# The seventh clamp of each batch on ScalarE, as a Relu, with the floor kept in the bias of the Ln

## Chip, cores and metric

One core of a Trainium2 chip runs the kernel. The metric is the device time in microseconds (us) of one execution, the median of several runs. Engines are named as in the profile: PE (TensorE), DVE (VectorE), ACT (ScalarE), POOL (GpSimd), and SP (SyncE), which issues most of the DMAs.

## The reference

Sixteen batches of 256 tokens of width 128 go through one layer: attention with 16 heads of width 8, whose weights are an inverse power of the distance between query and key, a layer norm, a matmul in eight-bit steps, and a second layer norm.

```python
def _shepards_mha(Q, K, V):
    q2 = jnp.sum(Q * Q, axis=-1, keepdims=True)
    k2 = jnp.sum(K * K, axis=-1, keepdims=True)
    sq = q2 + jnp.swapaxes(k2, -1, -2) - 2.0 * jnp.einsum('bhqd,bhkd->bhqk', Q, K)
    dist = jnp.sqrt(jnp.maximum(sq, 0.0))
    W = (SHEP_EPS + dist) ** (-SHEP_P)              # SHEP_EPS 1e-4, SHEP_P 2
    W = W / (SHEP_EPS + jnp.sum(W, axis=-1, keepdims=True))
    return jnp.einsum('bhqk,bhkd->bhqd', W, V)
# O = gate * attention;  A = X + O @ W_out.T + b_out
# x = layernorm(x + A);  x = layernorm(x + int8_matmul(x, rhs))
```

## The kernel before

**Groups and steps.** Two batches make a group (GB = 2), so there are eight groups. The engines run through eight steps s = 0 to 7, each with its own hand-written order of instructions. In step s, four groups are in work at once. The distances of group s are computed (PE) and clamped (DVE) into the buffer `wts[s % 2]`. The weights of group s-1 are made from its clamped distances (ACT and POOL). The values of group s-2 are weighed with them, and the result is divided by the sum and gated. The output projection and both layer norms of group s-3 are done. Beside that, the inputs of group s+1 are normalised, projected and split. Steps 0 and 1 have an order of their own (`fill`); steps 2 to 7 (`step`) are the steady ones. Step 2 has no group s-3 yet, and step 7 has no next group to project. After step 7 there is a tail for the last groups.

**Pairs.** A batch has 16 heads; two heads make a pair, 128 partitions by 1024 elements in PSUM, in one of two buffers `sq_ps`. Pairs are numbered 0 to 7 in a batch; the seventh is pair 6. PE computes a pair with four matmuls (line 740), once the pair two places earlier has been taken out of its buffer. DVE takes it out with `clamp` (line 993), max(distance, 2^-72), into `wts`, and counts it in `sq_ok`.

**Weights.** Four pairs are a unit, 128x4096. For each of the four units of group s-1, ACT computes Ln (line 575) as soon as the unit's pairs are counted, and later Sigmoid (line 580) of half its negative plus a constant, which gives eps / (eps + distance). Ln and Sigmoid need different tables, so ACT does four Ln and then four Sigmoid in a step, each with a table load ahead of the first. POOL squares each unit in two halves, "squares" below (line 471): four of them (Sigmoids 0 and 1), then the last part of batch 1's split (`split_third`, line 476), then four more (Sigmoids 2 and 3). In step 7 VectorE takes two of the squares (chunks 3 and 7) itself, behind its last clamps (line 1075). In the tail, ACT, DVE and POOL share the squares of the last group.

**The split.** The projections of a batch are split into three bf16 parts: ACT copies them out (lines 545 to 547, `qk_evict`), DVE subtracts and rounds (lines 960, 964, 968), and line 974 (DVE, batch 0) or 476 (POOL, batch 1) makes the third. Then SP sends the parts to DRAM and reads them back as the operands `qop` and `kop` of the next step's distances.

**The norms.** The reciprocal square root of a layer norm is made on DVE from an integer seed (lines 1033 and 1034) and two refinements (`cubic`, lines 1040 to 1043; `newton`, 1047 to 1049), on tiles of 128x4. This happens twice in a step: after pair 2 of batch 0 (the first seed) and after pair 2 of batch 1 (the second seed). `normalise_out` on ACT (line 552) is the last operation of a group and waits for line 1063 on DVE.

**The order around the change.** All waits are written by hand, and each engine runs its instructions strictly in order. VectorE, batch 0: clamps 0 to 5 with the first seed between them, `gate` (999 to 1009), the split's 960, quantise (1086, 1089), 964, **clamp 6**, 968, `clip` (1093), clamp 7, 1100, 974. Batch 1: 1106, clamps 0 to 3 with the second seed after clamp 2 and the refinements after clamp 3, 960, clamps 4 and 5, `gate`, 964, 968, **clamps 6** and 7. ScalarE in a step: the next inputs' normalise, Ln 0 to 2, copies out of PSUM (`xnT`, `avs`), Ln 3, `qk_evict` of batch 0, Sigmoid 0, batch 0's values, Sigmoid 1, `xnT`, Sigmoid 2, `avs` (line 293), `qk_evict` of batch 1, Sigmoid 3, `normalise_out`, batch 1's values. In the tail VectorE's square of chunk 1 of the last group (line 1075) waits for that group's first Sigmoid, as POOL's squares do.

Of the kernel before, what the change touches and what calls it, by code (L numbers as in the profile page):

```python
# [30 lines left out]
ACT = mybir.ActivationFunctionType  # L31
# [6 lines left out]
GB = 2  # L38
NG = NB // GB
# [8 lines left out]
PAIRS = H // 2  # L48
PAIR = 2 * TT * T
UNIT = 4 * PAIR  # L50
UNITS = GB * PAIRS * PAIR // UNIT
UPB = UNITS // GB
# [10 lines left out]
LN_SCALE = 2.0 ** 8  # L63
# [10 lines left out]
FILL = 2  # L74
# [6 lines left out]
def attention_block(nc, X, W_in, b_in, W_out, b_out, rhs, out):  # L81
# [7 lines left out]
    with ctx:  # L89
# [6 lines left out]
        def sem(name):  # L96
            return ctx.enter_context(nc.semaphore(name))
# [137 lines left out]
        op_in, op_half = [sem(f"op_in{b}") for b in range(GB)], sem("op_half")  # L235

        sq_mm, sq_ok, ln_ok, sig_ok = sem("sq_mm"), sem("sq_ok"), sem("ln_ok"), sem("sig_ok")
        w_pool, w_dve, w_act = sem("w_pool"), sem("w_dve"), sem("w_act")

        LAST = {w_pool: (0, 2, 4), w_dve: (1, 3), w_act: (5, 6, 7)}  # L240
# [277 lines left out]
        def _(act):  # L518
# [51 lines left out]
                nc.scalar.activation(a, a, ACT.Square).then_inc(w_act, 1)  # L570

            def ln(t, w, n):
                act.wait_ge(sq_ok, t * (GB * PAIRS) + 4 * (n + 1))
                a = w[:, n * UNIT:(n + 1) * UNIT]
                nc.scalar.activation(a, a, ACT.Ln, scale=LN_SCALE).then_inc(ln_ok, 1)  # L575

            def sig(t, w, n):
                act.wait_ge(ln_ok, t * UNITS + n + 1)
# [28 lines left out]
            def step(s, u, k, half):  # L607
                p, e, a, f = has_p(k), has_e(k), has_a(k), has_f(k)
                t, w = s - 1, wts[1 - u]
                if p:  # L610
                    normalise(s + 1, 0)
                    normalise(s + 1, 1)
                if e:
                    ln(t, w, 0)
                    ln(t, w, 1)
                    ln(t, w, 2)
                if p:
                    evict_xT(act, by_scalar, s + 1, 0)
                    load_next_x(s + 1, 0, None if k is None else k + 1)
                if a and k != 2:  # L620
                    evict_sums(act, by_scalar, s - 2, 0, A_MAIN[0])
                if e:
                    ln(t, w, 3)
                if p:
                    qk_evict(s + 1, 0)
                if e:
                    sig(t, w, 0)
                if p and k != 2:
                    evict_vg(act, by_scalar, s + 1, 0)
                if e:  # L630
                    sig(t, w, 1)
                if p:
                    evict_xT(act, by_scalar, s + 1, 1)
                    load_next_x(s + 1, 1, None if k is None else k + 1)
                if e:
                    sig(t, w, 2)
                if a and k != 2:
                    evict_sums(act, by_scalar, s - 2, 1, A_MAIN[1])
                if p:
                    qk_evict(s + 1, 1)  # L640
                if e:
                    sig(t, w, 3)
                if f:
                    normalise_out(s - 3, F_MAIN[1 - u], s - 2)
                if p and k != 2:
                    evict_vg(act, by_scalar, s + 1, 1)
# [44 lines left out]
        def _(pe):  # L691
# [32 lines left out]
            def distances(t, b, p0, p1):  # L724
                for p in range(p0, p1):
                    i = t * (GB * PAIRS) + b * PAIRS + p
                    if isinstance(t, int) and t == 0 and b == 0:
                        if p == 0:
                            pe.wait_ge(op_half, 16 * READS)
                        if p == PAIRS // 2:  # L730
                            pe.wait_ge(op_in[b], 16 * READS)
                    elif p == 0:
                        pe.wait_ge(op_in[b], 16 * READS * (t + 1))
                    if not (isinstance(i, int) and i < 2):
                        pe.wait_ge(sq_ok, i - 1)
                    for hh in range(2):
                        h = 2 * p + hh
                        for n in range(TT):
                            c = (hh * TT + n) * T
                            last = nc.tensor.matmul(sq_ps[p % 2][:, c:c + T],  # L740
                                                    kop[b][:, h * T + n * PART:h * T + (n + 1) * PART],
                                                    qop[b][:, h * T:(h + 1) * T], start=True, stop=True)
                    last.then_inc(sq_mm, 1)
# [5 lines left out]
            def weigh(t, u, b, half, c0, c1, w):  # L749

                g = t * GB + b
                if c0 == 0:
                    if b == 0:
                        pe.wait_ge(vg_in[u], 16 * half)
                    if w is A_LAST[GB - 1]:
                        pe.wait_ge(sq_ok, NG * GB * PAIRS)
                    elif is_first(g):
                        pe.wait_ge(av_zero, 1)
                    else:
                        pe.wait_ge(o_ok, g)  # L760
# [173 lines left out]
        def _(dve):  # L934
# [177 lines left out]
            def clamps(t, u, b, p0, p1, first=False):  # L1112
                for p in range(p0, p1):
                    clamp(t, u, b, p, first)
# [21 lines left out]
            def step(s, u, k, half):  # L1136
# [38 lines left out]
                    quantise(s - 3, w)  # L1175
                if p:
                    part = split_squares(s + 1, 0)
                clamps(s, u, 0, 6, 7)
                if p:
                    after(part)  # L1180
                    part = split_second(s + 1, 0)
# [45 lines left out]
                if p:  # L1227
                    after(part)
                    split_second(s + 1, 1)
                clamps(s, u, 1, 6, 8)  # L1230
                if k == NG - 1:
                    square(k - 1, 3)
                    square(k - 1, 7)
# [188 lines left out]
```

## Time and profile before

| what | value |
|---|---|
| median of 3 runs | 471.91 us (471.59 to 472.09) |
| the profiled execution's own time | 470.46 us |
| its span, first to last instruction | 468.7 us |
| mean granted TensorE clock | 0.796 of full speed |
| step 5, start of its distances to those of step 6 | 249.77 to 303.67 us |

How to read it: the profile is one execution. A busy time counts an instruction from its start to its end, whatever it does in between. The time line lists each engine's instructions in order, and in square brackets the idle time ahead of one and what ended it. Steps 3 to 7 begin in this execution at about 146, 196, 250, 304 and 357 us, and the tail at about 404.

### The profile page before, as it was taken

To read this page: it belongs to the slowest core of one execution; us is meant where nothing else is said; L and a number is where in the kernel's file an instruction comes from. 1 tells how busy PE (TensorE), PEld (TensorE's weight loads), DVE (VectorE), ACT (ScalarE), POOL (GpSimd) and SP (SyncE) were. 2 spreads that over 40 slices of the span, in tenths; PEclk is the share of its full clock that TensorE was granted. 3 is DMA by queue.
4 is the path that set the end of the run, shared out by engine and by line. 5 is a ranking of instruction groups with operands and counts; after the bars stand their busy time and mean duration, and the time that the engine had idled before them with its cause. 6 is when DMAs were issued, how large, how long until landed. Compare 5 with 4: busy or idle time off the path is not lost.

```text
span 468.7 us, 5891 instructions
## 1 busy us (share of the span) xinstructions
PE 320.1 (68%) x2152; PEld 169.9 (36%) x2152; DVE 398.0 (85%) x804; ACT 330.9 (71%) x263; POOL 242.0 (52%) x80
## 2 busy tenths in 40 slices
PE   1676877398785777948578857688489454866951
PEld 0233333134444433424245423354245222433530
DVE  5694788996994999898995999879998999978486
ACT  2235478679998678977499575987499944997713
POOL 5200014929589366582919467390938796019000
PEclk9999999559896868777596677977688669695975
DMA  7167558277586506670086503871077700200001
GB/s 220 49 199 194 162 134 217 80 212 204 130 200 183 152 0 187 187 180 14 23 204 202 140 0 103 198 206 49 2 188 200 178 0 1 72 22 2 22 2 45
DMA packets 48307, 55.84 MB, mean 119 GB/s; under 512 B 2257, under 2 KB 39893, under 8 KB 45398
## 3 DMA queue, kind: packets, MB, share of 16 engines
q1 hardware_dynamic: 43942, 53.36, 42.3%
q10 hardware_dynamic: 4336, 2.10, 1.7%
q8 instruction: 17, 0.28, 0.3%
q14 instruction: 12, 0.10, 0.1%
HBM read 36.31 MB, written 19.14 MB: 118 GB/s over the span
## 4 chain that ended last, share of the span: by engine, by line
DVE 49%; PE 21%; DMA 16%; SPq 6%; issue 5%; ACT 2%; ACTq 0%; DVEq 0%
DVE wts L993 12%; DMA kop<-parts 11%; DMA parts<-parts_sb 5%; SPq L367 4%; PE sq_ps L740 4%; DVE parts_sb L968 4%; DVE rest L964 3%; DVE small L1034 3%; PE av_ps L776 3%; PE fm L803 3%; DVE parts_sb L974 3%; PE pm L709 2%; PE fm L804 2%; DVE small L1033 2%; DVE fm L1100 2%
## 5 line engine op out<-in xcount | busy, mean ns | idle before, releaser
L471 POOL TENSOR_TENSOR wts<-wts 128x2048 f32<-128x2048 f32 x54 | 202.7, 3783 | 62.2 <-ACT wts L580 62.2
L993 DVE TENSOR_SCALAR wts<-sq_ps 128x1024 f32<-128x1024 f32 x128 | 152.4, 1215 | 22.5 <-PE sq_ps L740 22.5
L740 PE MATMUL sq_ps<-qop,kop 120*128 120x256 bf16 x512 | 100.5, 343 | 80.0 <-DVE wts L993 56.9
L575 ACT ACTIVATE wts<-wts 128x4096 f32<-128x4096 f32 x32 | 114.1, 3608 | 4.3 <-DVE wts L993 4.1
L580 ACT ACTIVATE wts<-wts 128x4096 f32<-128x4096 f32 x32 | 115.2, 3618 | 0.3
L740 PEld LDWEIGHTS sq_ps<-qop,kop 120*128 120x128 bf16 x512 | 51.6, 116 | 123.1 <-DVE wts L993 66.2
L776 PE MATMUL av_ps<-wts,vg 128*9 128x256 f32 x960 | 77.5, 481 | 7.1 <-DVE o L1009 7.0
L476 POOL TENSOR_TENSOR parts_sb<-rest,parts_sb 128x1024 bf16<-128x1024 f32 x7 | 15.0, 2137 | 102.2 <-DVE parts_sb L968 102.2
L776 PEld LDWEIGHTS av_ps<-wts,vg 128*9 128x9 f32 x960 | 27.6, 108 | 49.2 <-issue 28.2
L545 ACT ACTIVATE parts_sb<-pm 128x512 bf16<-128x512 f32 x16 | 9.5, 594 | 34.7 <-PE pm L710 23.9
L720 PE MATMUL pm<-w_vg,xnT 128*128 128x256 f32 x64 | 27.6, 521 | 9.2 <-DVE rest L960 9.2
L709 PE MATMUL pm<-xnT,w_qk 128*128 128x256 f32 x64 | 28.6, 539 | 2.2 <-DMA bias<-wts 1.8
L293 ACT ACTIVATE xnT<-pm 128x256 f32<-128x256 f32 x16 | 6.0, 377 | 31.4 <-PE pm L693 31.3
L515 POOL TENSOR_TENSOR wts<-wts 128x2048 f32<-128x2048 f32 x3 | 14.8, 4964 | 22.9 <-ACT wts L580 22.9
L1017 DVE BATCH_NORM_STATS2 small<-fm 128x6 f32<-128x128 f32 x28 | 6.2, 285 | 20.7 <-PE fm L805 20.7
L968 DVE CAST parts_sb<-rest 128x1024 bf16<-128x1024 f32 x16 | 23.4, 1462 | 0.3
L293 ACT ACTIVATE avs<-av_ps 128x1024 f32<-128x1024 f32 x11 | 11.2, 1015 | 16.7 <-PE av_ps L776 16.7
L964 DVE TENSOR_TENSOR rest<-rest,parts_sb 128x512 f32<-128x512 f32 x16 | 22.7, 1421 | 0.0
L693 PE MATMUL av_ps<-ident,avs 128*128 128x128 f32 x120 | 20.4, 326 | 0.7 <-DVE avs L296 0.7
L974 DVE TENSOR_TENSOR parts_sb<-rest,parts_sb 128x1024 bf16<-128x1024 f32 x9 | 20.6, 2284 | 0.1
L720 PEld LDWEIGHTS pm<-w_vg,xnT 128*128 128x128 f32 x64 | 11.8, 231 | 16.8 <-issue 8.4
L693 PEld LDWEIGHTS av_ps<-ident,avs 128*128 128x128 f32 x120 | 16.9, 169 | 2.1 <-DVE avs L296 0.9
(157 smaller groups left out, 449.9 us busy)
## 6 DMA issues: line engine op xcount, KB each, us to landing
parts<-parts_sb SPq DMA_DIRECT2D x16, 768.0 KB, 4.2
kop<-parts SPq DMA_DIRECT2D x60, 192.0 KB
qop<-parts SPq DMA_DIRECT2D x15, 576.0 KB
vg<-vg_stage SPq DMA_DIRECT2D x16, 272.0 KB, 4.5
vg<-vg SPq DMA_DIRECT2D x8, 544.0 KB, 9.5
qop<-parts SPq DMA_DIRECT2D x15, 192.0 KB
xres<-in_L_attn_X SPq DMA_DIRECT2D x8, 256.0 KB, 9.2
xin<-in_L_attn_X ACTq DMA_DIRECT2D x14, 128.0 KB, 3.6
```

The lines of the kernel that those rows point to most:

```text
L471: nc.gpsimd.tensor_tensor(a, a, a, ALU.mult).then_inc(w_pool, n)
L575: nc.scalar.activation(a, a, ACT.Ln, scale=LN_SCALE).then_inc(ln_ok, 1)
L580: nc.scalar.activation(a, a, ACT.Sigmoid, scale=-0.5, bias=SIG_BIAS).then_inc(sig_ok, 1)
L693: return nc.tensor.transpose(dst, src, idn)
L709: nc.tensor.matmul(a, w_qk[:, side, :], xnT[:, :], start=True, stop=False)
L720: nc.tensor.matmul(a, xnT[:, n * PART:(n + 1) * PART], wv, start=True, stop=False)
L740: last = nc.tensor.matmul(sq_ps[p % 2][:, c:c + T], kop[b][:, h * T + n * PART:h * T + (n + 1) * PART], qop[b][:, h * T:(h + 1) * T], star ...
L776: last = nc.tensor.matmul(w.av[32 * j:32 * j + VW, c, :], vg[u][:, b * TT + kt, h * VW:(h + 1) * VW], wts[u][:, at:at + T], start=(kt == 0 ...
L964: return mark(nc.vector.tensor_tensor(rest[:, :, 1, :], rest[:, :, 1, :], parts[:, :, 1, 0, :], ALU.subtract))
L968: last = nc.vector.tensor_copy(parts[:, :, :, 1, :], rest[:, :, :, :])
L974: nc.vector.tensor_tensor(parts[:, :, :, 2, :], rest[:, :, :, :], parts[:, :, :, 1, :], ALU.subtract).then_inc(split_ok, 1)
L993: nc.vector.tensor_scalar(wts[u][:, at:at + PAIR], sq_ps[p % 2][:, :], SQ_FLOOR, None, ALU.max).then_inc(sq_ok, 1)
```

## The change

In steps 2 to 7 clamp 6 of each batch moves from VectorE to ScalarE. It becomes a Relu from PSUM into `wts`, counted in a semaphore of its own, `sq_act`. ScalarE runs it right after `qk_evict` of the same batch number, so batch 0's stands ahead of the Sigmoid table load and Sigmoid 0, and batch 1's ahead of Sigmoid 3. A Relu leaves a floor of 0 and not of 2^-72, so every Ln gets the bias 2^-72 times its scale. Whoever waits for pairs (ScalarE's Ln, TensorE's distances, the last weighing) now waits for both semaphores, each with its share of the count.

```diff
+        sq_act = sem("sq_act")
+        BY_SCALAR = (6, PAIRS + 6)
+        def scalar_pairs(i):
+            t, p = divmod(i, GB * PAIRS)
+            return max(t - FILL, 0) * len(BY_SCALAR) + (sum(c < p for c in BY_SCALAR) if t >= FILL else 0)
+        def wait_evicted(eng, pairs):
+            eng.wait_ge(sq_ok, pairs - scalar_pairs(pairs))
+            if scalar_pairs(pairs):
+                eng.wait_ge(sq_act, scalar_pairs(pairs))
...
             def ln(t, w, n):
-                act.wait_ge(sq_ok, t * (GB * PAIRS) + 4 * (n + 1))
+                wait_evicted(act, t * (GB * PAIRS) + 4 * (n + 1))
                 a = w[:, n * UNIT:(n + 1) * UNIT]
-                nc.scalar.activation(a, a, ACT.Ln, scale=LN_SCALE).then_inc(ln_ok, 1)
+                nc.scalar.activation(a, a, ACT.Ln, scale=LN_SCALE, bias=SQ_FLOOR * LN_SCALE).then_inc(ln_ok, 1)
+            def clamp(s, u, b):
+                i = s * (GB * PAIRS) + b * PAIRS + 6
+                act.wait_ge(av_mm, ((s - 2) * GB + b) * UPB + 2)
+                act.wait_ge(sq_mm, i + 1)
+                at = (b * PAIRS + 6) * PAIR
+                nc.scalar.activation(wts[u][:, at:at + PAIR], sq_ps[0][:, :], ACT.Relu).then_inc(sq_act, 1)
...
                 if p:
                     qk_evict(s + 1, 0)
+                clamp(s, u, 0)
                 if e:
                     sig(t, w, 0)
...
                 if p:
                     qk_evict(s + 1, 1)
+                clamp(s, u, 1)
                 if e:
                     sig(t, w, 3)
...
                     if not (isinstance(i, int) and i < 2):
-                        pe.wait_ge(sq_ok, i - 1)
+                        wait_evicted(pe, i - 1)
...
                     part = split_squares(s + 1, 0)
-                clamps(s, u, 0, 6, 7)
                 if p:
                     after(part)
                     part = split_second(s + 1, 0)
...
                     split_second(s + 1, 1)
-                clamps(s, u, 1, 6, 8)
+                clamps(s, u, 1, 7, 8)
```

## Rows read from the trace of the kernel before

**Rows 1.** The page: busy time, share of the span and instructions of each engine.

```profile
PE 320.1 (68%) x2152; PEld 169.9 (36%) x2152; DVE 398.0 (85%) x804; ACT 330.9 (71%) x263; POOL 242.0 (52%) x80
```

**Rows 2.** The page: the chain that ended last, shares by engine.

```profile
DVE 49%; PE 21%; DMA 16%; SPq 6%; issue 5%; ACT 2%; ACTq 0%; DVEq 0%
```

**Rows 3.** The tile `rest`: line, engine, operation, count: ns least/median/most, first and last start.

```profile
L964 DVE TENSOR_TENSOR rest<-rest,parts_sb x16: 680/682/3951, 18.8 to 352.3; 128x512 f32<-128x512 f32 x16
L968 DVE CAST parts_sb<-rest x16: 676/694/3974, 19.6 to 353.0; 128x1024 bf16<-128x1024 f32 x16
L974 DVE TENSOR_TENSOR parts_sb<-rest,parts_sb x9: 1224/2119/4503, 20.3 to 338.1; 128x1024 bf16<-128x1024 f32 x9
```

**Rows 4.** Timeline of VectorE, steps 5 and 7, tail: start us, us, what.

```profile
259.32 3.52 DVE L1034 TENSOR_SCALAR small<-small 128x4 int32<-128x4 int32 x1
...
274.37 3.95 DVE L964 TENSOR_TENSOR rest<-rest,parts_sb 128x512 f32<-128x512 f32 x1
...
279.37 2.95 DVE L968 CAST parts_sb<-rest 128x1024 bf16<-128x1024 f32 x1
...
284.74 2.12 DVE L974 TENSOR_TENSOR parts_sb<-rest,parts_sb 128x1024 bf16<-128x1024 f32 x1
...
291.81 0.16 DVE L1033 TENSOR_SCALAR small<-small 128x4 f32<-128x4 f32 x1
292.00 0.17 DVE L1034 TENSOR_SCALAR small<-small 128x4 int32<-128x4 int32 x1
...
393.32 3.48 DVE L1043 SCALAR_TENSOR_TENSOR small<-small 128x4 f32<-128x4 f32 x1
...
397.51 2.36 DVE L993 TENSOR_SCALAR wts<-sq_ps 128x1024 f32<-128x1024 f32 x2
...
422.37 3.11 DVE L1075 TENSOR_TENSOR wts<-wts 128x2048 f32<-128x2048 f32 x1
```

**Rows 5.** Timeline of GpSimd, steps 5 and 7, tail (a row holds several squares).

```profile
248.55 14.28 POOL L471 TENSOR_TENSOR wts<-wts 128x2048 f32<-128x2048 f32 x4
274.17 16.15 POOL L471 TENSOR_TENSOR wts<-wts 128x2048 f32<-128x2048 f32 x4 [11.35 <-ACT wts L580]
...
373.12 17.83 POOL L471 TENSOR_TENSOR wts<-wts 128x2048 f32<-128x2048 f32 x5 [2.93 <-ACT wts L580]
...
419.74 14.81 POOL L515 TENSOR_TENSOR wts<-wts 128x2048 f32<-128x2048 f32 x3 [22.95 <-ACT wts L580]
```

**Rows 6.** Groups by line: count, busy us, mean ns, idle before and releaser.

```profile
L993 DVE TENSOR_SCALAR wts<-sq_ps 128x1024 f32<-128x1024 f32 x128 | 152.4, 1215 | 22.5 <-PE sq_ps L740 22.5
...
L293 ACT ACTIVATE avs<-av_ps 128x1024 f32<-128x1024 f32 x11 | 11.2, 1015 | 16.7 <-PE av_ps L776 16.7
...
L580 ACT ACT_TABLE_LOAD x8 | 10.3, 1283 | 0.2
```

**Rows 7.** Timeline of ScalarE, steps 5 and 7 and the tail.

```profile
261.53 1.02 ACT L293 ACTIVATE avs<-av_ps 128x1024 f32<-128x1024 f32 x1 [3.47 <-PE av_ps L776]
...
270.47 3.62 ACT L580 ACTIVATE wts<-wts 128x4096 f32<-128x4096 f32 x1
...
292.90 3.63 ACT L580 ACTIVATE wts<-wts 128x4096 f32<-128x4096 f32 x1
...
397.62 1.65 ACT L552 ACTIVATE z<-z,small 128x128 f32<-128x128 f32 x4 [4.58 <-DVE small L1063]
...
400.58 14.14 ACT L575 ACTIVATE wts<-wts 128x4096 f32<-128x4096 f32 x4
...
416.04 10.63 ACT L580 ACTIVATE wts<-wts 128x4096 f32<-128x4096 f32 x3
```

**Rows 8.** Timeline of TensorE, matmuls of distances in steps 5 and 7.

```profile
269.24 1.91 PE L740 MATMUL sq_ps<-qop,kop 120*128 120x256 bf16 x8
...
372.00 1.03 PE L740 MATMUL sq_ps<-qop,kop 120*128 120x256 bf16 x4 [1.41 <-DVE wts L993]
...
398.79 2.17 PE L740 MATMUL sq_ps<-qop,kop 120*128 120x256 bf16 x8 [5.30 <-DVE wts L993]
```

More of the change, by code:

```diff
@@ L755, in weigh @@
                     if w is A_LAST[GB - 1]:
-                        pe.wait_ge(sq_ok, NG * GB * PAIRS)
+                        wait_evicted(pe, NG * GB * PAIRS)
                     elif is_first(g):
```

## Prediction

> **What bounds the kernel now.** I read the busy times first [rows 1]: VectorE (DVE) is busiest, 398.0 of 468.7 us, ScalarE (ACT) has 330.9, GpSimd (POOL) 242.0. So moving a DVE instruction to ACT looks right at first sight. The chain that ended last [rows 2] agrees in the large: 49% DVE, only 2% ACT. But a busy VectorE isn't a computing VectorE here. In the tile view of `rest` [rows 3] the same three instructions of the split have minima of 0.68, 0.68 and 1.22 us and maxima of 3.95, 3.97 and 4.50. The DVE timeline of step 5 (s = 5) shows when [rows 4]: the 128x4 instruction of line 1034 starts at 259.32 and takes 3.52 us, to 262.84; line 964 takes 3.95, line 968 2.95, line 974 2.12. POOL's timeline [rows 5] has four squares from 248.55 for 14.28 us, to 262.83, which is where line 1034 came free, and four more from 274.17 to 290.32, over all three stalled split instructions. So a DVE instruction that works from SBUF waits until POOL's running square (3.57 us) has ended, and the next square then goes ahead of the next such DVE instruction; clamps, which read PSUM, do not wait. Line 1034 takes 0.17 when nothing holds it (292.00), so in step 5 this costs 3.35 + 3.27 + 2.27 + 0.90 = 9.8 us, all booked as DVE work. POOL's squares are released by ACT's Sigmoids (line 580), and these are what the change moves.
>
> **What leaves and what comes.** Twelve clamps leave VectorE (steps 2 to 7, batch 0 and 1). One takes 1.215 us by its group [rows 6], some 1.13 from start to start when two run together (2.36 for two, [rows 4]): 12 x 1.13 = 13.6 us is the most that VectorE can give up as work. Twelve Relu come to ScalarE; none is in the trace, the nearest row is its Copy of the same 128x1024 f32 from PSUM, 1.015 us [rows 6]. Bounds 0.92 (overlapped with the next) and 1.22 (DVE's time); I take 1.02, so 12.2 us.
>
> The Trainium skill, "ScalarE: Activation LUTs", Rules for kernel authors, speaks against the move: relu and max belong on VectorE. For this tile the rows say otherwise, 1.015 us on ScalarE and 1.215 on VectorE; by the page's rule the Relu would be the dearer of the two, at most 12 x 0.2 us on ScalarE.
>
> **Batch 0's Relu, step 5.** Before, ScalarE runs the first Sigmoid 270.47 to 274.09, with its table load of 1.283 right ahead [rows 6, 7]; POOL starts at 274.17. Now the Relu sits ahead of the table load and needs pair 6: the eight matmuls of pairs 6 and 7 run 269.24 to 271.15 [rows 8], so pair 6 is there at about 270.2. Relu to 271.3, table to 272.6, Sigmoid to 276.2, POOL from 276.3: 2.1 us later. VectorE meanwhile runs free: line 964 from 274.37 in 0.68, no clamp, line 968 in 0.69, to 275.8; from the end of 968 to the start of 974 were 2.42 us (282.32 to 284.74), so 974 is ready at 278.2, not 284.74. There POOL's first square is in the way until 279.9: 974 ends at 281.1, not 286.86. So **5.8 us are gained** in the middle of the step, and batch 0's parts leave that much earlier. But from there line 1033 is reached after the same 4.95 us (286.86 to 291.81), at 286.1. POOL's other squares run 281.1 to 284.6, to 288.2 and, after 1033 has slipped in, to 291.9: line 1034 ends at about 292.1. Before, POOL was done by then and 1034 ended at 292.00 + 0.17 = 292.17. **The whole gain is given back to the second seed.** What decides this half is the first Sigmoid's end plus four squares, and the Sigmoid is now later.
>
> **The first half of each step** doesn't yield much either: the seed of line 1034 ends with POOL's fourth square (262.84 against 262.83), and the squares start when split_third of batch 1 has run, which the change doesn't move. If VectorE gets there earlier it stalls longer. At best, 1034 slips in one square earlier and only line 1040 waits for the last: 0.9 us. I take 0.4 for steps 5 and 6, nothing for steps 2 to 4 (in step 2 batch 1's split waits for ScalarE's Square, which is itself behind the later Sigmoids): 0.8 us, bounds 0 and 3.
>
> **Batch 1's Relu** is the costly one. It stands ahead of the fourth Sigmoid, which in step 5 ran at 292.90 [rows 7], before pair 6 of batch 1 exists (that pair needs clamp 4, which is behind the whole second seed on VectorE). ScalarE now waits for it, with the Sigmoid, normalise_out, the eviction of batch 1's values, the next normalise, the Ln table and three Ln queued behind. In steps 2 to 6 ScalarE has idle time for most of that (in step 5 it waited 3.47 us for the weighted sums after its three Ln [rows 7]), so I cost it at nothing there; without that cover every us of it would delay batch 0's weighted sums and with them the step. The output's store, which SP takes in order ahead of the next step's parts of batch 1, waits for the later normalise_out too; those parts are needed only in the middle of the step.
>
> In **step 7** it is on the path. Before: the fourth Sigmoid was done by about 393.1, ScalarE sat 4.58 us idle for VectorE and ran normalise_out at 397.62, and the four Ln of the last group from 400.58 [rows 7]. Now: pair 6 of batch 1 is the first half of the eight slow matmuls from 398.79 (2.17 us, [rows 8]), there at 399.85. Does that move? Relu 0 of step 7 waits for its own pair 6 (372.00 to 373.03, [rows 8]), so the Sigmoid ends about 379.0 less the 0.8 gained, POOL starts at 378.3, not 373.12, and five squares of 17.83 us [rows 5] end at 396.2 to 396.6. Before, line 1043 was stalled to 396.80 [rows 4] by the sixth. VectorE's seed is let go at the same moment, so pair 6 stays at 399.85; bounds 3.0 earlier (gains of all steps) and 2.0 later.
>
> Then Relu 1.02, Sigmoid 3.62, normalise_out 1.65 and the table 1.28 [rows 6, 7], with 0.1 of gaps: the Ln start at 407.5, **6.9 us later**, and the first Sigmoid of the last group ends not at 416.04 + 3.62 = 419.66 but at 426.6. On this hang POOL's last squares (419.74, [rows 5]) and VectorE's square of line 1075 at 422.37, which is on the chain to the end. That square took 3.11 us, until 425.41 after gaps, as POOL's square had begun ahead of it [rows 4, 5]. Of the 6.9 us, then, some come back: VectorE arrives first, starts at once and needs 2.25 (it came 22.5 us after pair 6, now some 2.7 later, as its own square of chunk 7 hangs on the fourth Sigmoid and on the POOL square that this releases: 25.2, against 26.8 for the Sigmoid): 428.9 against 425.4, 3.5 later. POOL's second chunk comes behind it, which the weighing of batch 0 feels with 0.3 to 1.5; I take 0.7.
>
> **Small parts.** The bias of the Ln: Sigmoid has one, and three take 10.63 us, 3.54 each, where four Ln take 14.14, 3.54 each [rows 7]; so 0. A second wait ahead of 96 pairs on TensorE and of the Ln: no row prices it; 0 to 0.05 each, hidden where the engine waits anyway, so 0.
>
> **Sum** on the profiled execution: 470.46 (span 468.7 and 1.76 around it) + 3.5 + 0.7 = 474.7. The median of the runs is 1.45 higher (471.91), so **476.1 us**.
>
> **Rivals.**
> (a) *The stalls go for good.* If POOL's squares did not re-form around the second seed, the 5.8 us would survive in steps 4, 5 and 6, pair 6 of step 7 would come 17.4 us earlier, and less the 4.2 of the tail the kernel would take 476.1 - 17.4 = 458.7 us. It decides in VectorE's second seed, and the sign turns from the point at which pair 6 of step 7 comes over 5.1 us earlier, less than a third of this. For it: lines 964 to 974 really were stalled 6.4 us a step. Against it: four squares follow the Sigmoid in any case, and 1034 shows that the seed waits for the last [rows 4, 5]. 0.12.
> (b) *It is hidden.* Gains of 3.3 to 5.1 us until pair 6 cancel the tail: within 0.9 us of 471.9. 0.13.
> (c) *POOL first in the tail.* If POOL's square beats VectorE's after the last group's first Sigmoid, line 1075 waits another 3.6: 479.7. 0.12. The rows have POOL 0.08 us behind a Sigmoid (274.09 to 274.17) but no VectorE instruction released by the same one. By the Trainium skill, "SBUF — State Buffer", Who interferes with whom, the shared port is given to whichever engine issues first, for a whole instruction; the stalls above agree, and by that rule this case hangs on who reacts first.
> (d) *The Relu switches tables.* Two more loads of 1.283 us per Relu, half of them on the path: 12 x 1.28 = 15 us, 491. Against it: Copy and Square already stand between Ln and Sigmoid, and there are eight loads of line 580 for eight groups [rows 6]. 0.02.
>
> **How the numbers follow.** Forecast 0.61, (a) 0.12, (b) 0.13, (c) 0.12, (d) 0.02. A change of 0.2% (0.9 us) is about what can be told from none here: faster is (a), 0.12; same (b), 0.13; slower the rest, 0.75. The forecast's own bounds are 476.1 less 3.0 and plus 2.0 + 0.8: 473.1 to 478.9. To hold 8 in 10 the range takes in (b) below and most of (c) above: 470.5 to 481.0.
>
> **What would show it.** Right: in step 5 line 964 and 968 at 0.7 us, parts some 5 us earlier, and line 1034 of the second half at 3 us or more; the second Relu idle before it for several us on TensorE's pair; the Ln of the last group 5 to 8 us after pair 6 of step 7, and VectorE waiting for ScalarE ahead of line 1075. Wrong: second seeds at 0.17 us, steps shorter than 52 us, or ScalarE idle again ahead of its last normalise_out.

## The result: 2% slower, over twice the move that was forecast

The kernel before has a median of 472.0 us in this comparison, the changed one 481.74 (478.23 to 482.88): ratio **1.0192 [1.0136, 1.0248]**. The forecast was 476.1 with a range of 470.5 to 481.0. The sign was right; the loss is 9.7 us, not 4.2, and the time lies above the range. Here and below a ratio, with its 95% interval, is taken from the fast runs of both kernels in one comparison (those within 1.5% of the kernel's fastest) and a median from all of them, so the quotient of two medians can differ from the ratio beside them.

The page of the changed kernel: busy times, and the chain that ended last (shares by engine).

```profile
PE 316.9 (66%) x2152; PEld 172.1 (36%) x2152; DVE 404.7 (84%) x792; ACT 340.2 (71%) x275; POOL 238.5 (50%) x80
...
DVE 40%; PE 22%; issue 12%; DMA 10%; ACT 10%; SPq 4%; ACTq 0%; DVEq 0%
```

Against [rows 1] VectorE has twelve instructions fewer and is busy 6.7 us longer. Against [rows 2] the chain has 10% of ScalarE where there were 2. The groups by line say why (count, busy us, mean ns, idle ahead and its releaser).

```profile
L597 ACT ACTIVATE wts<-sq_ps 128x1024 f32<-128x1024 f32 x12 | 12.3, 1023 | 62.1 <-PE sq_ps L764 62.0
...
L1058 DVE TENSOR_SCALAR small<-small 128x4 int32<-128x4 int32 x11 | 35.4, 3218 | 0.4
...
L602 ACT ACT_TABLE_LOAD x8 | 10.3, 1283 | 0.2
```

Line 597 is the Relu: 1.023 us each, but 62 us of ScalarE's idle time stand ahead of the twelve, all of it waiting for TensorE's pair, and nearly all of it ahead of batch 1's six. Line 1058 (1034 before) is the seed on 128x4 elements, now 3.2 us in the mean. The table loads are still eight, as in [rows 6].

For orientation by stage I take three marks: the start of POOL's split_third in steps 2 and 6 (142.69 and 358.63; before 140.37 and 353.82), and the start of its first square in the tail (433.75; before 419.74). The view of windows cut at these marks, first of the changed kernel, then of the one before (length, busy time of PE, PEld, DVE, ACT and POOL with the number of instructions, granted clock, DMA share, GB/s).

```profile
142.69:358.63 215.94, 148.37 (x1044) 84.80 (x1048) 193.52 (x349) 164.95 (x136) 126.52 (x37) 0.77 0.46 121
358.63:433.75 75.12, 46.58 (x399) 25.37 (x392) 64.85 (x121) 61.49 (x34) 37.80 (x11) 0.72 0.24 65
433.75:481.10 47.35, 23.66 (x224) 14.24 (x222) 35.25 (x123) 24.92 (x27) 14.81 (x3) 0.73 0.06 17
```

```profile
140.37:353.82 213.45, 152.43 (x1060) 83.88 (x1052) 189.36 (x357) 163.06 (x133) 129.64 (x36) 0.77 0.47 125
353.82:419.74 65.92, 44.03 (x392) 23.15 (x384) 60.43 (x121) 52.79 (x23) 37.80 (x12) 0.77 0.29 76
419.74:468.70 48.96, 26.51 (x224) 15.74 (x224) 35.21 (x127) 25.03 (x27) 14.81 (x3) 0.69 0.06 17
```

Four steady steps: +2.5 us. Step 7: **+9.2**. The tail: -1.6. Another 2.3 came ahead of the first mark. So the loss has a place, step 7, and the three engines say together what happens there. ScalarE's timeline, steps 5 to 7 and the tail (start, us, what, idle ahead):

```profile
274.84 1.02 ACT L597 ACTIVATE wts<-sq_ps 128x1024 f32<-128x1024 f32 x1
...
277.18 3.62 ACT L602 ACTIVATE wts<-wts 128x4096 f32<-128x4096 f32 x1
...
302.73 1.02 ACT L597 ACTIVATE wts<-sq_ps 128x1024 f32<-128x1024 f32 x1 [11.15 <-PE sq_ps L764]
...
356.94 1.02 ACT L597 ACTIVATE wts<-sq_ps 128x1024 f32<-128x1024 f32 x1 [11.36 <-PE sq_ps L764]
...
379.85 1.01 ACT L597 ACTIVATE wts<-sq_ps 128x1024 f32<-128x1024 f32 x1
380.88 1.28 ACT L602 ACT_TABLE_LOAD   x1
382.17 10.63 ACT L602 ACTIVATE wts<-wts 128x4096 f32<-128x4096 f32 x3
...
407.23 1.02 ACT L597 ACTIVATE wts<-sq_ps 128x1024 f32<-128x1024 f32 x1 [13.51 <-PE sq_ps L764]
408.15 3.61 ACT L602 ACTIVATE wts<-wts 128x4096 f32<-128x4096 f32 x1
411.65 1.64 ACT L566 ACTIVATE z<-z,small 128x128 f32<-128x128 f32 x4
413.31 1.28 ACT L589 ACT_TABLE_LOAD   x1
414.60 14.14 ACT L589 ACTIVATE wts<-wts 128x4096 f32<-128x4096 f32 x4
```

POOL's timeline, steps 5 and 7 and the tail:

```profile
280.87 15.26 POOL L485 TENSOR_TENSOR wts<-wts 128x2048 f32<-128x2048 f32 x4 [14.28 <-ACT wts L602]
...
385.87 17.83 POOL L485 TENSOR_TENSOR wts<-wts 128x2048 f32<-128x2048 f32 x5 [10.87 <-ACT wts L602]
411.90 3.60 POOL L485 TENSOR_TENSOR wts<-wts 128x2048 f32<-128x2048 f32 x1 [8.21 <-ACT wts L602]
433.75 14.81 POOL L529 TENSOR_TENSOR wts<-wts 128x2048 f32<-128x2048 f32 x3 [18.25 <-ACT wts L602]
```

VectorE's timeline, steps 5 and 7 and the tail:

```profile
278.81 0.68 DVE L988 TENSOR_TENSOR rest<-rest,parts_sb 128x512 f32<-128x512 f32 x1
279.53 0.69 DVE L992 CAST parts_sb<-rest 128x1024 bf16<-128x1024 f32 x1
...
292.63 3.52 DVE L1058 TENSOR_SCALAR small<-small 128x4 int32<-128x4 int32 x1
...
393.09 3.52 DVE L1058 TENSOR_SCALAR small<-small 128x4 int32<-128x4 int32 x1
...
397.66 2.50 DVE L1064 TENSOR_TENSOR small<-small 128x4 f32<-128x4 f32 x1
400.19 3.52 DVE L1065 TENSOR_TENSOR small<-small 128x4 f32<-128x4 f32 x1
...
433.47 1.21 DVE L310 COPY avs<-av_ps 128x1024 f32<-128x1024 f32 x1
...
434.93 4.57 DVE L1099 TENSOR_TENSOR wts<-wts 128x2048 f32<-128x2048 f32 x1
```

TensorE's timeline in step 7, pairs 6 and 7 of batch 0 and then of batch 1:

```profile
378.26 1.91 PE L764 MATMUL sq_ps<-qop,kop 120*128 120x256 bf16 x8
...
406.10 2.17 PE L764 MATMUL sq_ps<-qop,kop 120*128 120x256 bf16 x8 [7.34 <-DVE wts L1017]
```

In step 5 the split is free (0.68 and 0.69 where [rows 4] have 3.95 and 2.95) and the second seed stalls in its place. In step 7, POOL's five squares start at 385.87 instead of 373.12 [rows 5] and end at 403.70. Three small instructions of the second seed now stand behind them, each of which takes 0.15 to 0.17 us when free, and VectorE comes free with POOL's fifth square at 403.71; before, five squares were over by 390.95, and only the sixth held up one seed instruction [rows 4]. Pair 6 of batch 1 is ready at 407.2. Then comes Relu 1, and 7.37 us behind its start the four Ln of the last group. Why the squares start late shows in ScalarE's lines: from step 6's Relu 1 at 356.94 to step 7's first Sigmoid at 382.17 it has no idle time at all. Relu 0 of step 7 runs at 379.85, 0.6 us after its own pair is there (about 379.2, the first half of the eight matmuls from 378.26).

### The profile page after: what moved, and what is told of

It reads as the page before. It is cut to its first block, busy times and chain, and to the rows that moved or that the text cites. A ratio compares the mean times of both kernels' runs of the same rounds, so it can differ in the third digit from the quotient of the medians.

```text
span 481.1 us, 6003 instructions
## 1 busy us (share of the span) xinstructions
PE 316.9 (66%) x2152; PEld 172.1 (36%) x2152; DVE 404.7 (84%) x792; ACT 340.2 (71%) x275; POOL 238.5 (50%) x80
## 4 chain that ended last, share of the span: by engine, by line
DVE 40%; PE 22%; issue 12%; DMA 10%; ACT 10%; SPq 4%; ACTq 0%; DVEq 0%
DVE wts L1017 9%; DVE small L1058 5%; DMA kop<-parts 5%; DMA parts<-parts_sb 5%; ACT wts L589 4%; PE av_ps L800 4%; PE pm L744 3%; PE pm L733 3%; PE sq_ps L764 3%; DVE small L1057 2%; SPq L381 2%; PE av_ps L717 2%; PE fm L827 2%; DVE rest L988 2%; DVE parts_sb L992 2%
## 5 line engine op out<-in xcount | busy, mean ns | idle before, releaser
L485 POOL TENSOR_TENSOR wts<-wts 128x2048 f32<-128x2048 f32 x54 | 199.1, 3717 | 90.3 <-ACT wts L602 90.3
L1017 DVE TENSOR_SCALAR wts<-sq_ps 128x1024 f32<-128x1024 f32 x116 | 138.4, 1214 | 21.8 <-PE sq_ps L764 21.8
L800 PE MATMUL av_ps<-wts,vg 128*9 128x256 f32 x960 | 67.9, 435 | 5.1 <-DVE o L1033 5.1
L597 ACT ACTIVATE wts<-sq_ps 128x1024 f32<-128x1024 f32 x12 | 12.3, 1023 | 62.1 <-PE sq_ps L764 62.0
L800 PEld LDWEIGHTS av_ps<-wts,vg 128*9 128x9 f32 x960 | 25.7, 100 | 41.0 <-issue 18.4
L744 PE MATMUL pm<-w_vg,xnT 128*128 128x256 f32 x64 | 31.1, 579 | 7.4 <-DVE rest L984 7.3
L1058 DVE TENSOR_SCALAR small<-small 128x4 int32<-128x4 int32 x11 | 35.4, 3218 | 0.4
L717 PE MATMUL av_ps<-ident,avs 128*128 128x128 f32 x120 | 23.9, 365 | 3.9 <-ACT avs L307 3.2
L529 POOL TENSOR_TENSOR wts<-wts 128x2048 f32<-128x2048 f32 x3 | 14.8, 4964 | 18.2 <-ACT wts L602 18.2
L717 PEld LDWEIGHTS av_ps<-ident,avs 128*128 128x128 f32 x120 | 20.0, 193 | 6.3 <-ACT avs L307 3.9
L733 PEld LDWEIGHTS pm<-xnT,w_qk 128*128 128x128 f32 x64 | 13.6, 263 | 20.4 <-ACT xnT L307 15.4
L827 PE MATMUL fm<-xres,ident 128*128 128x128 f32 x56 | 15.3, 361 | 4.2 <-DVE o L310 4.1
```

Of the source, the lines that this page charges most:

```text
L485: nc.gpsimd.tensor_tensor(a, a, a, ALU.mult).then_inc(w_pool, n)
L717: return nc.tensor.transpose(dst, src, idn)
L733: nc.tensor.matmul(a, w_qk[:, side, :], xnT[:, :], start=True, stop=False)
L744: nc.tensor.matmul(a, xnT[:, n * PART:(n + 1) * PART], wv, start=True, stop=False)
L800: last = nc.tensor.matmul(w.av[32 * j:32 * j + VW, c, :], vg[u][:, b * TT + kt, h * VW:(h + 1) * VW], wts[u][:, at:at + T], start=(kt == 0 ...
L827: nc.tensor.matmul(a, ident[:, :], w.x[:, n, :], start=True, stop=False)
```

## The experiments

Two theories went into the first runs. *Order*: the loss comes from Relus that stand in ScalarE's order ahead of Sigmoids before their pair exists. *Count*: each Relu costs the same (9.7 us for 12), wherever it stands. A third reading, that TensorE's lower granted clock (0.757 against 0.796 over the span) is the cause, is looked at on the way; in the steady steps it is 0.77 in both kernels, and it falls (0.72 against 0.77) in step 7, where TensorE waits (busy 46.58 of 75.12 us, before 44.03 of 65.92). Of the changed kernel's four runs the shortest, 478.23 us, has the lowest clock, 0.756, so the clock doesn't order them.

**One batch's Relu alone.** The edit for batch 0; for batch 1 it is the mirror image, with `(PAIRS + 6,)` and batch 0's clamp 6 back on VectorE. In this diff and those below three dots mark lines left out; where only ScalarE's lines are shown, the counts in `scalar_pairs` and VectorE's `clamps` change to match.

```diff
-        BY_SCALAR = (6, PAIRS + 6)
+        BY_SCALAR = (6,)
...
-                clamp(s, u, 1)
...
-                clamps(s, u, 1, 7, 8)
+                clamps(s, u, 1, 6, 8)
```

> Only the seventh clamp of batch 0 is a Relu; that of batch 1 stays on VectorE. Theory (order): a Relu costs by what is queued behind it on ScalarE, not by its own microsecond. Ahead of Sigmoid 0 it delays POOL's squares by some 2 us, VectorE's split runs unstalled and the second seed stalls instead, so a step stays at 54 us; in step 7 the fourth Sigmoid is early as before and the last Ln start with VectorE's second seed: 472 to 475 us, and in the trace the second line 1034-like instruction (128x4 int32) at 3 us or more in steps 4 to 6. Rival (count): every Relu costs the same with its waits, 9.8 / 12 = 0.8 us: 476.9. Rival (clock): the loss is TensorE's lower granted clock: 481 at 0.76, or no loss at 0.80.

> Only the seventh clamp of batch 1 is a Relu; that of batch 0 stays on VectorE. Order: the Relu waits some 10 us for its pair with Sigmoid 3 behind it; in steps 3 to 6 ScalarE's copies and projections of the next step come 1 us or so late at most, in step 7 pair 6 stays near 400 us and the last Ln start 7 us later, of which 3.5 to 7 stay: 476 to 480 us, first split instructions stalled as before. Count: 476.9. Clock: 481 at 0.76 or 472 at 0.80.

Measured against the kernel before, run beside it: batch 0's alone 470.48 us, **0.9952 [0.9901, 1.0003]**; batch 1's alone 478.80, **1.0144 [1.0098, 1.0191]**. Six Relus each, so a price per Relu is out. Batch 0's alone came out below the 472 to 475 us that I gave, not clear of the kernel before; and of its signs in the trace only step 5 showed the second seed at 3.52 us, while in steps 4 and 6 it took 0.17 and the split stalled as before (its cast, line 991 here, 3.97 us).

**Batch 1's Relu one place later**, behind the fourth Sigmoid.

```diff
-                clamp(s, u, 1)
                 if e:
                     sig(t, w, 3)
+                clamp(s, u, 1)
                 if f:
                     normalise_out(s - 3, F_MAIN[1 - u], s - 2)
```

> Both Relu, but batch 1's stands behind Sigmoid 3, ahead of normalise_out. Order: Sigmoid 3 (3.6 us) no longer waits, so ScalarE reaches the next Ln 3.6 us earlier in each step, TensorE's projection no longer waits for the copy xnT, and the last Ln start 3.6 us earlier: 474 to 478 us, against 481.7 with the Relu ahead. Count: as the change, 481.7. Clock: 481.7.

Measured: 468.29, **0.9896 [0.9796, 0.9996]**, better than I expected. The same twelve Relus, batch 1's in each step moved past one instruction, and the loss of 1.9% is gone. With four runs and an interval that reaches 0.9996, that it is faster than the kernel before is hardly shown.

**No Relus in step 7.**

```diff
...
-                clamp(s, u, 0)
+                if k < NG - 1:
+                    clamp(s, u, 0)
...
-                clamp(s, u, 1)
+                if k < NG - 1:
+                    clamp(s, u, 1)
...
```

> Both Relu in steps 2 to 6; in step 7 both clamps are VectorE's again. Order: step 7 begins 4 to 5 us later than before, as in the change, but the fourth Sigmoid and the last Ln are then released by VectorE as before, so the 6.6 us of the tail and the 2.6 of step 7 are gone: 474 to 477 us. Count: 10 Relu, 480.1. Clock: 481.

Measured: 476.92, **1.0133 [1.0086, 1.0181]**, at the upper end for order. Its step 7 still took 71.1 us without any Relu in it. ScalarE's timeline shows the reason, first of this kernel, then of the one before:

```profile
353.67 1.02 ACT L597 ACTIVATE wts<-sq_ps 128x1024 f32<-128x1024 f32 x1 [10.10 <-PE sq_ps L766]
354.59 3.61 ACT L602 ACTIVATE wts<-wts 128x4096 f32<-128x4096 f32 x1
...
377.99 10.63 ACT L602 ACTIVATE wts<-wts 128x4096 f32<-128x4096 f32 x3
```

```profile
346.00 3.63 ACT L580 ACTIVATE wts<-wts 128x4096 f32<-128x4096 f32 x1
...
369.42 10.63 ACT L580 ACTIVATE wts<-wts 128x4096 f32<-128x4096 f32 x3
```

Step 6's Relu 1 ran at 353.67 and put the fourth Sigmoid at 354.59 (346.00 before), and with it normalise_out, the Ln and the next Sigmoid 0 (377.99 against 369.42; the mark of step 6 itself is 1.5 later, 355.35). So the second Relu of a step reaches into the next.

**The wait without the Relu.** The kernel before, with a wait for pair 6 and nothing else added.

```diff
                 if p:
                     qk_evict(s + 1, 1)
+                act.wait_ge(sq_mm, s * (GB * PAIRS) + PAIRS + 7)
                 if e:
                     sig(t, w, 3)
```

> The kernel before, VectorE doing every clamp, with one thing added: ScalarE waits for batch 1's pair 6 ahead of the fourth Sigmoid, where the changed kernel has Relu 1, and does nothing more there. If the wait in ScalarE's order is what the changed kernel pays for, this is slow without a single Relu: 1.0 to 3% over the kernel before (batch 1's Relu alone, which also takes a clamp from VectorE, gave 1.4%), with ScalarE idle some 10 us there in every steady step. If what is paid for is ScalarE's work (12 Relus of 1.02 us), nothing is added here: within 0.3% of the kernel before. If it is TensorE's lower granted clock by itself, the clock falls only where the time rises, and this run says nothing against the wait.

Measured: 472.88 against 467.07, **1.0162 [1.0109, 1.0215]**. The waits of this kernel (us in total, times, longest):

```profile
ACT wts L580 <- PE sq_ps L741: 35.1, 6, 14.5
```

No work is added, VectorE does every clamp, and the kernel is as slow as one with batch 1's Relus. The idle time is shorter in the steps than I wrote (3.2 to 4.4 us, not 10; 14.5 in step 7). What batch 1's Relu costs is **its wait, not its work**.

**POOL's squares made small.** In both kernels; then with batch 1's Relu behind the Sigmoid.

```diff
-                a = w[:, c * CHUNK:(c + 1) * CHUNK]
+                a = w[:, c * CHUNK:c * CHUNK + CHUNK // 8]
                 nc.gpsimd.tensor_tensor(a, a, a, ALU.mult).then_inc(w_pool, n)
```

> The kernel before with POOL's squares in the steps cut to an eighth of their columns; seven eighths of those squares are left out, so the sums are not the kernel's. It shows what POOL's squares cost VectorE. If VectorE's long seed and split instructions are long only because a square of POOL is under way, then the four squares of a batch take about 2 us in place of 15.3, the seed and the split fall to their free durations (0.2 and 0.7 us) and a step, bound by VectorE, loses up to the 8 to 10 us that those instructions now wait: 435 to 460 us. If they are long for another reason (a link to the instruction ahead, data that is late), they stay long and the time stays above 465 us.

> The changed kernel with the same cut of POOL's squares. The loop theory: what the second Relu costs comes through Relu 1, Sigmoid, Ln, Sigmoid 0, POOL's four squares and the second seed that stands blocked behind them; with the squares at 2 us that loop is some 13 us shorter than its 54.2 us and no longer sets the step, and VectorE is relieved of 2.4 us a step: from 10 us faster to 3 us slower than the cut kernel before. Rival, ScalarE by itself: a Relu that waits for its pair holds up ScalarE and the next projections whatever POOL does: 8 to 15 us slower than the cut kernel before. Rival, a price per Relu (9.7 us for 12): 9.7 us slower.

> The changed kernel with POOL's squares in the steps cut to an eighth (seven eighths of them left out) and batch 1's Relu put behind the fourth Sigmoid. With the cut, ScalarE was never idle for long in the steady steps (some 41 us each without Relus), and the changed order made them 45.7, of which two Relus are 2.04 and the wait ahead of the second 3.3. If that reading is right the wait goes and the Relus stay: some 43 us a step, 411 to 417 us in all. If a Relu costs the same wherever it stands: 427. If the Relus cost their relief of VectorE nothing: 401.

Measured: 401.02 us for the kernel before with small squares (466.8 without the cut, ratio 0.8624), 426.76 for the changed one, 407.75 with the Relu behind. The groups of the cut kernel before:

```profile
L964 DVE TENSOR_TENSOR rest<-rest,parts_sb 128x512 f32<-128x512 f32 x16 | 11.3, 708 | 0.0
...
L1034 DVE TENSOR_SCALAR small<-small 128x4 int32<-128x4 int32 x11 | 1.9, 170 | 0.4
```

The seed falls from 1389 ns to 170 and the split from 1421 to 708: they were long because of POOL's squares and of hardly anything else (the shortest split instruction takes 680), and more hung on that than I had expected (435 to 460 us). The other half of my loop theory fell: with the squares nearly gone the changed order should have cost nothing, and it cost 25.7 us. In these kernels ScalarE is hardly ever idle in the steps (busy 192.4 of the 200 us from 100 to 300 in the cut kernel before, whose steps take some 41 us each), so its wait is paid directly. The Relus' waits, of the changed kernel with the cut and then of the one with the Relu behind:

```profile
ACT wts L597 <- PE sq_ps L764: 20.0, 6, 3.5
```

```profile
ACT wts L597 <- PE sq_ps L764: 1.7, 2, 1.4
```

18.3 us less of waiting, 19.0 us less of time, for the same twelve Relus. This bears out the rival "ScalarE by itself" in kind: the wait does not need POOL to cost something. Its size does not fit: I gave the rival 8 to 15 us, and of the 25.7 some 5.7 are no wait of a Relu and were not taken apart. (The 407.75 came out under the 411 that I gave as least.)

**Versions without the costly places.** Batch 0's Relu in steps 2 to 6 only, twice; and both in steps 2 to 6 with batch 1's behind the Sigmoid (that kernel keeps its `clamp(s, u, 1)`, moved, and not in step 7). The edit of the first:

```diff
...
-                clamp(s, u, 0)
+                if k < NG - 1:
+                    clamp(s, u, 0)
...
-                clamp(s, u, 1)
...
```

> Only batch 0's Relu, and only in steps 2 to 6; VectorE does every clamp of batch 1 and of step 7. The order theory: in the run with batch 0's Relu alone POOL reached the last step 1.7 us earlier than in the kernel before, and lost 4.2 us in step 7, where Relu 0 waited 5.1 us for its pair ahead of Sigmoid 0; without that Relu step 7 keeps its old 65.9 us: 466 to 469 us where the kernel before gives 471 to 473. If step 7 grows by itself, from the new phase in which it begins, as in the run without step 7's Relus (71.1 us): 471 to 474. A price per Relu (0.8 us): 476.

> Batch 0's Relu in steps 2 to 6 once more, to narrow its interval: 1.0 to 1.6% under the kernel before if the gain of the first run holds, within 0.3% of it if that was the spread between executions.

> Both Relus in steps 2 to 6, batch 1's behind Sigmoid 3, and none in step 7. The order theory: the steps as in the run with batch 1's Relu behind (POOL at the last step 1.8 us earlier than before), step 7 without the waits of its own Relus: 464 to 469 us. If step 7 is late from step 6's Relu 1, which puts off the Ln and Sigmoid 0 of the next group, it stays at 71 us: 470 to 473. A price per Relu (0.8 us for ten): 480.

Measured: 460.71, **0.9871 [0.9788, 0.9954]**, and again 463.82, **0.9933 [0.9895, 0.9972]**; with both Relus 464.19, 0.9996 [0.9958, 1.0034]. The first is the one version here that beats the kernel before in two comparisons, by 0.7 and 1.3%. The second, with twice the runs, fell short of the 1.0 to 1.6% that I gave. Its granted clock, 0.783, is below that of the kernel before (0.796): a lower clock does not by itself make the kernel slow. The third did not reach what I expected: a Relu behind the Sigmoid still waits (7.07 us in step 6) ahead of normalise_out and the next Ln, and step 7 took 69.0 us.

**Step 7 taken apart.** Relus in step 7 alone, then one of the two alone, and last the changed order in steps 2 to 5 with only batch 0's Relu in step 6 and none in step 7. The edit of the first; the others change the conditions and `BY_SCALAR` (the last has `k < NG - 1` and `k < NG - 2`).

```diff
...
-                clamp(s, u, 0)
+                if k == NG - 1:
+                    clamp(s, u, 0)
...
-                clamp(s, u, 1)
+                if k == NG - 1:
+                    clamp(s, u, 1)
...
```

> Relus in step 7 alone, two of twelve; VectorE clamps everything in steps 2 to 6. Read from the runs so far, the changed kernel's step 7 took 9.2 us more than before's, and 5.2 more where only steps 2 to 6 had Relus (step 6's Relu 1 delays step 7's Sigmoid 0): step 7's own Relus are worth 4.0, by their waits for pair 6: 0.7 to 1.3% over the kernel before. A price per Relu (0.8 us): 0.35%. Nothing in step 7: within 0.2%.

> One Relu in the whole kernel: batch 0's in step 7. It waits some 3.5 to 5 us for its pair ahead of Sigmoid 0 and starts POOL's squares later, as in the run with batch 0's Relu alone, whose step 7 was 4.2 us longer: 0.5 to 1.0% over the kernel before. If all of the loss is Relu 1's: within 0.2%.

> One Relu in the whole kernel: batch 1's in step 7. If the last Ln is set by it: pair 6 is ready when VectorE would clamp it, and Relu, Sigmoid, normalised output and table load, 7.5 us, now come after it: 1.3 to 1.7% over the kernel before. If Relu 0 is needed too (it makes pair 6 late): under 0.7%. A price per Relu: 0.17%.

> The changed order in steps 2 to 5, in step 6 batch 0's Relu alone, in step 7 none. If the steady steps net to nothing and the loss is all in step 7 (from its own Relus and from step 6's Relu 1, which holds up Sigmoid 3, the next Ln and the next Sigmoid 0 by 8 us): step 7 falls back from 71 to some 63 to 66 us, and the time is 1.0% under to 0.3% over the kernel before. If the steady steps lose by themselves: 1.0 to 1.5% over, as without step 7's Relus (1.3%).

Measured: step 7's two Relus alone 477.32, **1.0215 [1.0150, 1.0279]**, more than I expected and as much as all twelve; Relu 0 alone 475.56, **1.0094 [1.0058, 1.0130]**; Relu 1 alone 475.15, **1.0051 [1.0010, 1.0092]**, less than the 1.3 to 1.7% that I gave it, so its full price needs Relu 0 too; the changed order without step 7's Relus and step 6's second one 469.70, **0.9964 [0.9937, 0.9992]**. The last settles the place: the other nine Relus net to nothing or a little gain, and the loss is made by three of twelve. VectorE's timeline in step 7 of the kernel with Relu 0 alone, and under it ScalarE's:

```profile
390.56 2.96 DVE L1057 TENSOR_SCALAR small<-small 128x4 f32<-128x4 f32 x1
393.55 3.52 DVE L1058 TENSOR_SCALAR small<-small 128x4 int32<-128x4 int32 x1
...
398.12 2.50 DVE L1064 TENSOR_TENSOR small<-small 128x4 f32<-128x4 f32 x1
400.66 3.52 DVE L1065 TENSOR_TENSOR small<-small 128x4 f32<-128x4 f32 x1
```

```profile
405.40 1.65 ACT L566 ACTIVATE z<-z,small 128x128 f32<-128x128 f32 x4 [11.27 <-DVE small L1087]
```

Relu 0 by itself, which waited 6.91 us for its pair (I had 3.5 to 5), makes the collision of the squares with the second seed: they start 27.3 us behind the mark of step 6, as in the changed kernel (27.2), where the kernel before has 19.3. ScalarE then waits 11.27 us for VectorE ahead of its last normalise_out. In the changed order to step 5 (the last of the four) it is absent: POOL's five squares started 19.4 us behind the mark, and step 7 took 62.7 us.

The stages of one profiled execution each, in us, cut at the same marks:

| kernel | marks of steps 2 to 6 | step 7 | ratio of the runs |
|---|---|---|---|
| before | 213.5 | 65.9 | 1 |
| changed | 215.9 | 75.1 | 1.0192 |
| no Relus, wait only | 216.2 | 72.1 | 1.0162 |
| step 7's Relu 0 only | 214.2 | 72.0 | 1.0094 |
| step 7's Relu 1 only | 207.7 | 76.1 | 1.0051 |
| changed order to step 5 | 215.9 | 62.7 | 0.9964 |
| batch 1's only | 211.0 | 74.4 | 1.0144 |
| both, none in step 7 | 213.2 | 71.1 | 1.0133 |
| batch 0's only | 207.5 | 70.1 | 0.9952 |
| both, 1 behind Sigmoid | 208.4 | 73.3 | 0.9896 |
| both, 1 behind, none in step 7 | 205.5 | 69.0 | 0.9996 |
| batch 0's, none in step 7 | 204.6 and 208.7 | 62.5 and 65.8 | 0.9871 and 0.9933 |

The steady steps of kernels that have no Relu in them differ by themselves, from 207.7 to 214.2, so a difference of 2.5 there between two profiled executions says little. Step 7 separates more clearly: 62.5 to 65.9 only where neither step 7 nor the second half of step 6 has a Relu, or its wait, on ScalarE. But a row is one execution, and not always a typical one (that of "both, 1 behind Sigmoid" took 473.16 us, the other three runs of that kernel 467.62 to 468.49), and a long step 7 often follows short steps (207.7 and 76.1; 208.4 and 73.3). The price of a version is in the ratio; the table only helps to place it.

## Why the prediction was right or wrong, step by step

In the profile's own time the forecast ended at 468.7 + 3.5 + 0.7 = 472.9; the span is 481.1, so 8.2 us are missing.

- **The step that failed: "pair 6 stays at 399.85" in step 7.** It came at 407.2, 7.4 later, where my bound was 2.0; with 1.1 more in the tail and 0.3 less on the path between, this is the whole of the miss. The mechanism was the one I gave (the seed is let go as POOL's fifth square ends: 403.70 and 403.71), but the start of the squares was wrong: 385.87, where I had 378.3. Of the 7.6 between them 5.6 were there at the mark of step 6, which came 4.8 later than before and not 0.8 earlier; within step 7 batch 0's pair 6 came 1.4 later behind that mark than before, and ScalarE, without a gap since step 6's Relu 1, took it another 0.6 late.
- **The step under it: batch 1's Relu "cost at nothing" in steps 2 to 6**, covered by ScalarE's idle time. In the middle steps the cost is in fact small (the changed order to step 5: 0.9964), but not in step 6, whose Relu 1 delays step 7's Sigmoid 0 and squares. Cover is left nowhere: in step 5 too ScalarE has no idle time from Relu 1 (248.52) to the first Sigmoid (277.18), and Relu 1 returns every 54.21 us (248.52, 302.73, 356.94). It costs little there because the steps before, from mark to mark, already took 51.9 to 54.2 us. The bare wait is worth 1.6%, and 1.3% remain when step 7 has no Relu. My own text said what happens without the cover; I had read it from step 5, and not asked it of step 6.
- **Steps 2 to 6 otherwise.** I had the first half gain 0.8 and the middle of the step give everything back. The giving back is right, in rows: split at 0.68 and 0.69, second seed at 3.52. Counted from the mark of step 4 (246.45 before, 250.20 now), the split of step 5 ends 5.1 us earlier (I had 5.8) and the second seed 0.2 later. The 0.8 did not show. Of the 4.8 us at step 6's mark, 2.3 came before step 2's mark and 2.5 after; given the spread of such marks between kernels, I can't say which part of them is the change.
- **The path from pair 6 to the last Ln was right**: Relu 1.02, Sigmoid 3.61, normalise_out 1.64, table 1.28; 7.37 us from the Relu's start to the Ln, where I had 7.65.
- **The tail.** I had VectorE ahead of POOL and waiting for the Sigmoid. It was rival (c) in its outcome: POOL's square from 433.75, VectorE's at 434.93 in 4.57. But no race decided it: VectorE was still in a copy (433.47) when the Sigmoid ended at 433.67. It got to its square 27.8 us behind pair 6, where I had 25.2; its own two squares before that, held up by POOL's, had taken 7.89 us and not 4.48. At this square the price of (c) was paid: it ended 5.8 us behind the Sigmoid, where I had 2.3. At the end of the span most of that was gone: from the first Sigmoid's end I had 46.3 us and it took 47.4, 1.1 us of the miss. What took up the rest was not looked into.
- **Rival (a)** got a small chance and was not seen, in the changed kernel or in other placements. With both Relus ahead of their Sigmoids the stalls re-formed, as I said. In the version that is 0.7 to 1.3% faster (batch 0's Relu in steps 2 to 6) they did not go either: the cast of the split took 3.97 to 4.01 us in each of steps 3 to 6 of its first profile. Its steps, 204.6 and 208.7 in the table, are no proof of a gain there, as a kernel without a Relu in them had 207.7. **(b)** was not seen. **(d)** fell: eight table loads of line 602 for eight groups. The Trainium skill, "ScalarE: Activation LUTs", Table sets: the hidden batching unit, has relu as filler in every set; the eight loads agree.
- **The port.** The cut squares show directly that POOL's squares make the stalls: the seed goes from 1389 to 170 ns. My sentence that a DVE instruction that works from SBUF waits is too wide: in the kernel before, four instructions on 128x6 from SBUF (line 1022) took 0.38 us together at 257.06, in the midst of four squares, and a reduction of 128x512 (line 1079) 0.67 at 376.28. The Trainium skill, "SBUF — State Buffer", Who interferes with whom, says that issue order decides who blocks, for a whole instruction; the trace agrees, with 3.52 us for an instruction of 0.17.

What stays open: why the steady steps of one and the same code differ by some 6 us between executions, and so how much of the 4.8 us the change itself makes. The difference comes in whole steps: with step 7's Relu 1 only, two successive steps without a Relu took 54.15 and 50.11 us, and the four squares behind Sigmoid 0 had waited 11.51 and 7.47 us for it.

## What to carry to other kernels

An instruction that is cheap by its duration (1.02 us, and shorter than the one it replaces) can cost its wait: before it is put into an in-order queue, find when its input exists in every step, the last one above all, and list what stands behind it. Idle time of an engine in a middle step is no cover for a step whose end lies on the path. When an engine's long instructions are stalls, ask which other engine's start time decides where they fall, and keep the moved work off that engine's trigger.

## What the runs showed that I had not expected

- POOL's squares cost this kernel far more than the stalls that I had summed (9.8 us in step 5): without seven eighths of them it takes 401.0 us instead of 466.8, and ScalarE, not VectorE, then fills the steps.
- A bare wait in ScalarE's order, with no work behind it, made the kernel 1.6% slower.
- The costs do not add: step 7's Relus alone 2.15%, all others without them 1.3%, all together 1.9%. Each is a delay of the same path, and the longer one hides the other: in the changed kernel step 6's Relu 1 brings ScalarE to step 7's Relu 0 at 379.85, and that Relu's own pair would have held it until about 379.2 anyway.
